# Expert layer: a batch's reciprocal deviations by Ln and Exp on ScalarE instead of a power on GpSimd, statistics two tiles earlier

## The edit

The power that turned the variances of a batch into reciprocal deviations is no longer made on GpSimd. GpSimd makes the variances and signals; ScalarE takes the logarithm and then the exponential of -0.5 times it, straight into the scale; GpSimd makes the shift from that. The ready-made helper `rstd` stays in use in attention. The leads change: the statistics go from 53 slots ahead to 55, the variances from 45 to 47, ScalarE's two operations stand at 45, GpSimd's last two steps stay at 43 and the normalisation at 40. A constant of -0.5 and its memset are gone.

```diff
--- before.py
+++ after.py
@@ -135,7 +135,7 @@
     settle()
     done(pool.tensor_tensor(diff, diff, spread, ALU.add))
     settle(True)
-    done(pool.tensor_scalar(diff, diff, 0.25, eps, ALU.mult, ALU.add))
+    return pool.tensor_scalar(diff, diff, 0.25, eps, ALU.mult, ALU.add)
 
 
 def rstd(pool, done, settle, tmp, scale_out, shift_out, minus_half, more=0.0):
@@ -859,7 +859,7 @@
                     pool.wait_ge(row_counts, n + 1)
                     wait(pool, y_done, n)
                     t = [row_tmp[:, i, :] for i in range(5)]
-                    variances(pool, done, settle, row_stats[:, par, :, :], t[0:3], W, EPS_ROW)
+                    done(variances(pool, done, settle, row_stats[:, par, :, :], t[0:3], W, EPS_ROW))
                     rstd(pool, done, settle, t[0:3], t[3], t[4], minus_half[:]).then_inc(row_ready, 1)
                     pool.wait_ge(row_ready, n + 1)
                     rows = y[:, par, :, :]
@@ -873,7 +873,7 @@
                     pool.wait_ge(pix_counts, n + 1)
                     wait(pool, pix_ready, n)
                     t = [pix_tmp[:, i, :] for i in range(3)]
-                    variances(pool, done, settle, pix_stats[:, par, :, :], t, C, EPS_PIX)
+                    done(variances(pool, done, settle, pix_stats[:, par, :, :], t, C, EPS_PIX))
                     rstd(pool, done, settle, t, pix_scale[:, par, 0, :], pix_scale[:, par, 1, :],
                          minus_half[:, 0:QROWS]).then_inc(pix_ready, 1)
 
@@ -986,10 +986,12 @@
 GROUP = 2
 MANY = GROUP * TILES
 GAP_LEAD = 8
-STATS_LEAD, VARIANCES_LEAD, SCALES_LEAD, NORM_LEAD = 53, 45, 43, 40
+STATS_LEAD, VARIANCES_LEAD, RSTD_LEAD, SHIFTS_LEAD, NORM_LEAD = 55, 47, 45, 43, 40
+
+SCALE_STEPS = 7
 FIRST = -STATS_LEAD
 LOADS_AHEAD = 9
-MOE_STEPS_A_TURN = RING * (TILES + RSTD_STEPS)
+MOE_STEPS_A_TURN = RING * (TILES + SCALE_STEPS)
 
 
 def batch_at(slot, lead):
@@ -1049,7 +1051,7 @@
         r_sum = sb("r_sum", [D, E])
         ident = sb("ident2", [128, 128])
         number = sb("number", [TILE, MANY, E])
-        minus_half = sb("minus_half2", [TILE, TILES])
+        ln_var = sb("ln_var", [TILE, TILES])
         counts = sb("counts", [TILE, 2, TILES, 6])
         stat_tmp = sb("stat_tmp", [TILE, 3, TILES])
         t_scale = sb("t_scale", [TILE, 2, 2, TILES])
@@ -1081,9 +1083,8 @@
             @block.gpsimd
             def _(pool):
                 pool.memset(ident[:], 0.0).then_inc(set_const, 1)
-                pool.memset(minus_half[:], -0.5).then_inc(set_const, 1)
                 pool.memset(ones[:], 1.0).then_inc(set_const, 1)
-                pool.wait_ge(set_const, 3)
+                pool.wait_ge(set_const, 2)
                 pool.affine_select(out=ident[:], in_=ident[:], compare_op=ALU.not_equal, fill=1.0, base=0,
                                    pattern=[[-1, 128]], channel_multiplier=1).then_inc(set_const, 1)
                 for e in range(E):
@@ -1092,7 +1093,7 @@
 
             @block.tensor
             def _(pe):
-                pe.wait_ge(set_const, 3)
+                pe.wait_ge(set_const, 2)
                 pe.wait_ge(set_in, 16 * 4)
                 flat = e_raw.rearrange("p e w -> p (e w)")
                 for b in range(2):
@@ -1102,7 +1103,7 @@
             @block.vector
             def _(dve):
                 dve.wait_ge(set_in, 16 * 4)
-                dve.wait_ge(set_const, 5)
+                dve.wait_ge(set_const, 4)
                 dve.wait_ge(summed_up, 1)
                 for b in range(2):
                     cols = slice(b * 512, (b + 1) * 512)
@@ -1126,6 +1127,9 @@
 
         t_landed = [sem(f"t_landed{i}") for i in range(RING)]
         counted = sem("counted")
+        var_ready = sem("var_ready")
+        ln_ready = sem("ln_ready")
+        rstd_ready = sem("rstd_ready")
         scale_ready = sem("scale_ready")
         norm_done = sem("norm_done")
         hi_done = sem("hi_done")
@@ -1262,6 +1266,12 @@
                     act.wait_ge(aux_full[bank], before + 1)
                     return bank, ps_a[bank]
 
+                def scales(turn, b):
+                    act.wait_ge(var_ready, RING * turn + b + 1)
+                    act.activation(ln_var[:], stat_tmp[:, 1, :], ACT.Ln).then_inc(ln_ready, 1)
+                    act.wait_ge(ln_ready, RING * turn + b + 1)
+                    act.activation(t_scale[:, b % 2, 0, :], ln_var[:], ACT.Exp, scale=-0.5).then_inc(rstd_ready, 1)
+
                 def normalise(turn, b, t):
                     if t == 0:
                         act.wait_ge(scale_ready, RING * turn + b + 1)
@@ -1294,6 +1304,9 @@
                     last.then_inc(act_read[y], 1)
 
                 def jobs(turn, slot):
+                    b = batch_at(slot, RSTD_LEAD)
+                    if b is not None:
+                        scales(turn, b)
                     for t in range(TILES):
                         b = batch_at(slot, NORM_LEAD - t)
                         if b is not None:
@@ -1459,19 +1472,23 @@
                 def batch_variances(turn, b):
                     pool.wait_ge(counted, TILES * (RING * turn + b + 1))
                     wait(pool, scale_ready, RING * turn + b)
-                    variances(pool, done, settle, counts[:, b % 2, :, :], stat, D, EPS_TOKEN)
-
-                def batch_scales(turn, b):
-                    rstd(pool, done, settle, stat, t_scale[:, b % 2, 0, :], t_scale[:, b % 2, 1, :], minus_half[:],
-                         CONSTANT).then_inc(scale_ready, 1)
+                    variances(pool, done, settle, counts[:, b % 2, :, :], stat, D, EPS_TOKEN).then_inc(var_ready, 1)
+
+                def batch_shifts(turn, b):
+                    total, _, spread = stat
+                    pool.wait_ge(rstd_ready, RING * turn + b + 1)
+                    done(pool.tensor_tensor(spread, total, t_scale[:, b % 2, 0, :], ALU.mult))
+                    settle(True)
+                    pool.tensor_scalar(t_scale[:, b % 2, 1, :], spread, -0.5, CONSTANT, ALU.mult, ALU.add
+                                       ).then_inc(scale_ready, 1)
 
                 def scales(turn, slot):
                     b = batch_at(slot, VARIANCES_LEAD)
                     if b is not None:
                         batch_variances(turn, b)
-                    b = batch_at(slot, SCALES_LEAD)
+                    b = batch_at(slot, SHIFTS_LEAD)
                     if b is not None:
-                        batch_scales(turn, b)
+                        batch_shifts(turn, b)
 
                 def steps_so_far():
                     return count[0] + MOE_STEPS_A_TURN * count[1]
@@ -1515,7 +1532,7 @@
                         scales(turn, slot + 1)
                         halved = add_halves(turn, slot, paired)
                         add_dve_part(turn, slot, halved)
-                    assert count[0] == ahead + RING * RSTD_STEPS + TILES * RING
+                    assert count[0] == ahead + MOE_STEPS_A_TURN
 
 
 # ---- launch: one core; inputs and outputs as the reference has them ----
```

## What the kernel has to compute

```python
def _ln_t(v, eps=1e-5):
    m = jnp.mean(v, axis=-1, keepdims=True)
    s = jnp.var(v, axis=-1, keepdims=True)
    return (v - m) / jnp.sqrt(s + eps)

def _L0_ffn_ref(x, router_w, router_b, expert_w, expert_b):
    router_probs = softmax(x @ router_w + router_b)
    top_p, top_i = top_k(router_probs, 2)
    top_p = top_p / sum(top_p)
    expert_out = einsum('bnd,edc->bnec', x, expert_w) + expert_b   # 8 experts, 128 x 128 each
    gathered = take_along_axis(expert_out, top_i[..., None], axis=2)
    return einsum('bnk,bnkc->bnc', top_p, gathered)

x = x + attention(_ln_c(x))
t = tokens(x)                    # 98304 tokens of 128
t = t + _L0_ffn_ref(_ln_t(t), ...)
```

## The kernel as it stood

| | before |
|---|---|
| time, median of 3 runs | 5185.71 us (5179.82 to 5201.26) |
| time of the profiled execution | 5195.2 us |
| its span in the profile | 5193.4 us |
| TensorE busy, whole span | 4847.4 us (93%) |
| VectorE busy | 3936.1 us (76%) |
| ScalarE busy | 3769.2 us (73%) |
| GpSimd busy | 3416.4 us (66%) |
| granted TensorE clock, mean | 0.988 |

### Profiler output for the unedited kernel

How to read it: one execution, slowest core, us unless ns; L and a number is a source line. 1 busy time by engine, 2 the same in 40 slices (tenths; PEclk the granted TensorE clock), 3 DMA queues, 4 the chain that set the end, 5 groups by cost and what they waited for, 6 DMA issues and landing times. The chain is left out here.

```text
span 5193.4 us, 136697 instructions
## 1 busy us (share of the span) xinstructions
PE 4847.4 (93%) x38519; PEld 3622.6 (70%) x38519; DVE 3936.1 (76%) x9088; ACT 3769.2 (73%) x8417; POOL 3416.4 (66%) x6649
## 2 busy tenths in 40 slices
PE   4999999999999999999999999996999999999998
PEld 3677677777677777777777777674777777777776
DVE  4666667766667667676677666675899999999999
ACT  2777777777777777777777677775778788777887
POOL 5455555555555555564565555554899989989998
PEclk9999999999999999999999999998999999999999
DMA  2666676666676676666666666666112112112112
GB/s 75 159 167 160 155 171 157 162 168 153 160 168 160 163 169 162 161 159 161 163 158 163 164 157 157 167 161 177 50 67 68 67 67 72 67 67 69 66 67 68
DMA packets 343448, 681.83 MB, mean 131 GB/s; under 512 B 70188, under 2 KB 109352, under 8 KB 342632
## 3 DMA queue, kind: packets, MB, share of 16 engines
q1 hardware_dynamic: 334832, 670.38, 50.9%
q10 hardware_dynamic: 7800, 2.01, 0.2%
HBM read 174.66 MB, written 108.53 MB: 55 GB/s over the span
## 5 line engine op out<-in xcount | busy, mean ns | idle before, releaser
L684 DVE TENSOR_REDUCE neg_max<-ps_s 128x4 f32<-128x1024 f32 x975 | 1189.6, 1220 | 550.2 <-PE ps_s L385 542.8
L530 ACT ACTIVATE prob<-ps_t 128x1024 f32<-128x1024 f32 x972 | 995.1, 1024 | 491.3 <-PE ps_t L401 485.4
L422 PE MATMUL ps_o<-prob,v_sb 128*32 128x256 f32 x7776 | 1027.9, 385 | 15.9 <-ACT prob L530 15.8
L1291 ACT ACTIVATE scaled<-ps_y,gate 128x128 f32<-128x128 f32 x3072 | 887.0, 388 | 114.6 <-PE ps_y L1233 101.5
L1408 DVE SCALAR_TENSOR_TENSOR part<-ps_y,gate,part 128x128 f32<-128x128 f32 x2304 | 790.1, 343 | 35.7
L401 PE MATMUL ps_t<-st 97*128 97x256 f32 x3888 | 664.5, 293 | 42.7 <-DMA st<-max_rows 42.5
L385 PE MATMUL ps_s<-st 96*128 96x256 f32 x3900 | 663.8, 293 | 30.0 <-DVE neg_max L684 21.1
L422 PE MATMUL ps_r<-prob,ones 128*32 128x256 f32 x5184 | 685.3, 385 | 0.0
L401 PEld LDWEIGHTS ps_t<-st 97*128 97x128 f32 x3888 | 546.1, 190 | 177.5 <-DMA st<-max_rows 82.6
L666 DVE SCALAR_TENSOR_TENSOR nat<-ps_w,qk_bias,nat 128x512 fp32r<-128x512 f32 x492 | 366.6, 745 | 371.3 <-ACT nat L569 371.3
L1233 PE MATMUL ps_y<-e_hi,t_hi 128*128 128x512 f32 x1536 | 555.3, 443 | 90.0 <-DVE part L1408 61.6
(11 more groups left out here) (174 smaller groups left out, 11544.0 us busy)
## 6 DMA issues: line engine op xcount, KB each, us to landing
st<-nat SPq DMA_DIRECT2D x1312, 192.0 KB, 4.0
st<-nat SPq DMA_DIRECT2D x1312, 96.0 KB, 3.3
t_in<-mixed SPq DMA_DIRECT2D x105, 512.0 KB, 3.7
out_dram<-t_out SPq DMA_DIRECT2D x192, 256.0 KB, 2.2
y<-in_x_dram SPq DMA_DIRECT2D x152, 256.0 KB, 2.8
acc<-in_x_dram SPq DMA_DIRECT2D x148, 256.0 KB, 3.1
mixed<-acc SPq DMA_DIRECT2D x111, 256.0 KB, 2.6
mixed<-acc SPq DMA_DIRECT2D x185, 128.0 KB, 2.4
```

The lines of the kernel that those rows point to most:

```text
L422: mm = pe.matmul(bank[first:first + HD, cols], left, prob[:, h, half * SEQ:(half + 1) * SEQ], start=(half == 0), stop=(half == 1), tile_po ...
L530: act.activation(prob[:, 2 * pair:2 * pair + 2, :].rearrange("p h s -> p (h s)"), ps_t[:], ACT.Exp, scale=SCALE).then_inc(exp_done, 1)
L684: dve.tensor_reduce(neg_max[:, k % 2, 4 * pair:4 * pair + 4], ps_s[:].rearrange("p (a t) -> p a t", a=4), AX.X, ALU.max, negate=True).then ...
L1291: last = act.activation(scaled[:, p, slot % 2, e - ON_DVE, :], ps_y[y][1][:, (e - ON_DVE) * D:(e - ON_DVE + 1) * D], ACT.Copy, scale=gate[ ...
```

## On the chip

New time over old: 1.0037, so close to no change.

| | before | after |
|---|---|---|
| time, median of 11 runs each | 5190.55 us | 5208.86 us |
| ratio to before, 95% interval | | 1.0037 (1.0025 to 1.005) |
| span of the profiled execution | 5193.4 us | 5207.9 us |
| VectorE busy, whole span | 3936.1 us | 3964.2 us |
| ScalarE busy | 3769.2 us | 3832.9 us |

The changed kernel is slower by 18 us (13 to 26 us by the interval). GpSimd lost 175 us of work, and VectorE, whose program has the same arithmetic, was busy 28 us longer.

The account below looks back on a forecast made before the run. VectorE was taken to set the expert stage's pace, its work unchanged. Regained waits (8.9 us upper half, 6 us TensorE) and a tail about 5 us shorter were summed to 10 to 20 us, giving 5170 us, range 5140 to 5193.

Parts of the forecast that it names:

- VectorE sets the pace and GpSimd runs just as full behind it: Expert stage, last 1.46 ms: VectorE at 95% sets the pace, GpSimd at 91%; a batch of eight tiles takes 15.9 us.
- VectorE's work stays as it is: Expert stage: the change takes 152 us of power off GpSimd but leaves VectorE's work, so most of 159 us is off the path.
- ScalarE's wait for the scales should nearly go: Expert stage, ScalarE: its wait of 1.9 us a batch (178 us) nearly goes; it gains two operations of some 0.2 us.
- VectorE wins back its waits for the upper half and for TensorE, 15 us: Expert stage, VectorE: it can win back 8.9 us of waiting for the upper half and 6 us for TensorE.
- The tail ends 5 us sooner: End of the expert stage: GpSimd, some five tiles (10 us) behind, has less to do and ends about 5 us sooner.
- The strongest way to be slower: Expert stage: earlier statistics and the ScalarE hand-over make VectorE wait 0.5 us a batch, 48 us, 5234 us; slower by over 0.5%: 0.07.
- The remark that GpSimd might hold VectorE back in ways that the waits don't list: Expert stage: if GpSimd holds VectorE back unlisted, the gain could reach 45 us; faster by over 0.5%: 0.30.
- The forecast that the time stays within 0.5%: Whole kernel: the time changes by no more than 0.5% either way, chance 0.63.

## Afterwards

### Why the prediction was wrong

**The main cause of the outcome.** The changed kernel is 18 us slower because VectorE, which sets the pace of the expert stage, is held up longer by GpSimd's additions. Twelve of its instructions for the choice of experts read two operands from SBUF, and one that begins well inside a GpSimd addition does not end before 0.15 us after that addition's end. The change moved GpSimd's work in time against VectorE's: the power is gone, the variances stand one pair of tiles sooner, and GpSimd now waits for VectorE (121.8 us in 1200), for which it had no wait before. The additions then meet other steps. Those twelve instructions took 5.38 us per two batches before and 6.00 us after, 30 us over the stage, of which 9 came back from VectorE's wait for the upper half. The loop grew by 21 us; it began 2.5 us sooner and the tail behind it is 4.4 us shorter, which leaves 14.5 us between the two profiled executions and 18 us between the medians. That GpSimd's additions are the cause was shown by cutting them to four columns in both kernels (the rest of the sums is left out): the twelve instructions fell to 3.15 and 3.14 us, and the times to 5065.6 and 5064.8 us, with nothing left of the difference.

**VectorE sets the pace and GpSimd runs just as full behind it: right in the first half.** TensorE waited for VectorE's banks in both kernels, and VectorE was idle for only 71 us of the loop's 1523 before and 65 of 1544 after. GpSimd was as much at its limit in the kernel before: it waited only 4 us of the loop for the other engines' results, and 11% of the span was its share of the chain that ended last. But the two engines being full at once was read as two independent loads. They were coupled: part of VectorE's 95% busy time was standing still inside instructions, 109 us of the loop: the twelve instructions took 260 us of it, and 151 us with GpSimd's additions cut to four columns.

**VectorE's work stays as it is: this is the step that failed.** The instructions stayed, their durations did not. Those of the twelve instructions rose by 0.62 us per two batches, 30 us, where the sum of the gains put this term at nothing. The rows to see it stood in the trace of the kernel before: 128-column steps of the same form took 279 ns on one line and 771 ns on another. The forecast took busy time for work.

**ScalarE's wait for the scales should nearly go: right.** It went from 178 us to none, and the two new operations took 0.22 and 0.21 us as estimated. The time that this freed on ScalarE shortened nothing: ScalarE now waits longer for TensorE's products, 174 us in 1200 instead of 79.

**VectorE wins back its waits for the upper half and for TensorE, 15 us: half right.** The first went from 8.9 us to none; the wait for TensorE did not shrink: 11.3 us against 6.0.

**The tail ends 5 us sooner: right.** GpSimd ended 5.25 us behind VectorE before and 0.89 after. In the loop, too, its last addition of a pair of tiles ended 5.1 us after VectorE had begun the next tile, and 1.1 us after the change.

**The strongest way to be slower, that the earlier statistics and the passing of the deviations to ScalarE and back make VectorE wait: wrong cause.** With the statistics alone two tiles sooner the kernel took 5189.82 us, ratio 1.0000. The hand-over to ScalarE cost nothing either: with a power on GpSimd and the new leads the kernel took 5255 us without it and 5252 us with it.

**The remark that GpSimd might hold VectorE back in ways that the waits don't list: right in kind.** It does, inside instructions. But it was counted as a gain of up to 45 us from relieving GpSimd, as if fewer instructions there meant less holding. The power that was taken away did not hold VectorE up: instructions with two SBUF operands that began beside it kept their 0.28 us. The additions, which do, all stayed and only met other steps.

**The forecast that the time stays within 0.5% held by luck.** The time rose by 0.37%, but by a loss of 21 us in the loop where a gain of 15 us there was expected.

**Neither half of the change has a cost that adds up.** With the power gone and the old leads the kernel took 5229 us (+38 against the kernel before on the same chip), with the new leads and the power 5255 us (+68), with both halves of the change 5209 us (+18). What counts is how GpSimd's additions and VectorE's steps fall together. Why the additions meet the steps in just this way in each kernel stays open; nothing here forecasts it. The sum of the twelve durations tells it afterwards: 5.38, 6.00, 6.47 and 6.95 us per two batches go with 15.88, 16.11, 16.30 and 16.59 us a batch.

### What to carry to other kernels

Compare the durations of instructions of one shape and kind across lines before taking busy time for work; where the same operation takes 0.28 us here and 0.77 us there, look in the timeline at what the other engine runs at that moment. Where VectorE has steps with two SBUF operands beside long GpSimd operations, a change of GpSimd's load or order can move VectorE's time either way, and by more than the waits that one had meant to win: three such changes of this kernel cost 18, 38 and 68 us, and with the new leads in place the missing power won some 43 us. Moving VectorE's statistics alone, with GpSimd's order kept, cost nothing. The prize is in taking the collisions away, not in relieving GpSimd of what doesn't collide: at most about 120 us of this kernel, by the kernels whose additions were cut to four columns, which also leave most of GpSimd's work out.

### What the runs showed of the hardware

- A VectorE instruction with two SBUF operands that begins more than 0.1 us into one of GpSimd's additions, and would be done before it, ends 0.15 us after it (0.03 us for one on 16 columns). In the changed kernel an instruction of 0.28 us took up to 1.37 us so. The trace counts the standing as VectorE busy, and lists no wait for it. An instruction on 16 columns is held like one on 128: 165 ns alone, 943 ns in the mean with the new leads and the power.
- The addition can be the one that is held. In the kernel before, 47 instructions of one line began within 0.01 us of an addition; they took 0.28 us, and the addition 1.41 to 1.43 us instead of some 1.3. In the changed kernel, 23 of the same line began 0.03 to 0.05 us after the start of an addition of 0.73 us: in 14 cases the VectorE instruction took 0.84 us and the addition 0.73, in 9 cases they took 0.28 and 0.91.
- GpSimd's power on 8 columns took 1.65 us and held up none of the 141 two-operand instructions that began 0.75 us or more after its start in the kernel before, nor 48 that began 0.25 to 0.64 us after it in the kernel with the new leads and the power (0.27 to 0.29 us each). No run shows what one at its very start would meet.
